# Score products of a token layer: 128 contracted rows for one head, or 32 rows for each of two heads back to back

### What is the reference?

```python
k_top = max(1, int(L * TOP_FRAC))                  # 102
q, k, v = split_heads(x @ q_w + q_b), split_heads(x @ k_w + k_b), split_heads(x @ v_w + v_b)
_, top_idx = jax.lax.top_k(jnp.sum(q * q, axis=-1), k_top)
...
scores = jnp.einsum('bhld,bhmd->bhlm', q * mask, k) * scale
probs = jax.nn.softmax(scores, axis=-1)
attn = jnp.einsum('bhlm,bhmd->bhld', probs, v)
...
h1 = _layernorm(x + attn_out, ln1_g, ln1_b)
ff = jax.nn.relu(h1 @ f1_w + f1_b) @ f2_w + f2_b
h2 = _layernorm(h1 + ff, ln2_g, ln2_b)
# then fused = h2 + attn_out, a convolution over tokens, relu, and the max of token pairs
```

### What was edited?

A score product takes only the 32 rows in which the queries of its head pair (`h // 2`) lie, and two heads from neighbouring pairs, so of different 32-row strips, are issued one behind the other into the two banks. Heads are taken in the order 0, 2, 1, 3, 4, 6, 5, 7. A pair of scores waits for the exponentials of both heads before it. The turning of the probabilities and the sum over values each move one step later.

```diff
+        ORDER = (0, 2, 1, 3, 4, 6, 5, 7)
+        QUAD = 32
...
-                def score(u, p, h):
-                    if h == 0:
+                def score_pair(u, p, n):
+                    if n == 0:
                         pe.wait_ge(q_diag_ready[u], p + 1)
                         pe.wait_ge(kT_ready[u], p + 1)
-                    if h >= 2:
-                        pe.wait_ge(probs_ready[u], START + H0 * p + h - 1)
-                    nc.tensor.matmul(bank[u][h % 2][0:TOP, :], q_diag[u][:, h, :], kT[u][:, :],
-                                     start=True, stop=True).then_inc(scores_done[u], 1)
+                    else:
+                        pe.wait_ge(probs_ready[u], START + H0 * p + n)
+                    for k in range(2):
+                        h = ORDER[n + k]
+                        own = slice(h // 2 * QUAD, (h // 2 + 1) * QUAD)
+                        nc.tensor.matmul(bank[u][k][0:TOP, :], q_diag[u][own, h, :], kT[u][own, :],
+                                         start=True, stop=True).then_inc(scores_done[u], 1)
...
                     for s in range(H0 + 2):
-                        if a and s < H0:
-                            score(*a, s)
+                        if a and s < H0 and s % 2 == 0:
+                            score_pair(*a, s)
                         if a and s == 1:
                             mean_value(*a)
-                        if a and 1 <= s <= H0:
-                            turn_probs(*a, s - 1)
                         if a and s >= 2:
-                            sum_values(*a, s - 2)
+                            turn_probs(*a, s - 2)
+                        if a and s >= 3:
+                            sum_values(*a, s - 3)
...
                     if a:
+                        sum_values(*a, H0 - 1)
                         place_outputs(*a)
...
-                    for s in range(H0 + 1):
+                    for s in range(H0 + 2):
+                        if a and s >= 2:
+                            copy_probsT(*a, s - 2)
                         if a and s < H0:
                             raise_scores(*a, s)
                         if a and s == 1:
                             copy_mean(*a)
-                        if a and s >= 1:
-                            copy_probsT(*a, s - 1)
```

More of the change, by code:

```diff
@@ L546, in turn_probs, with sum_values @@
                     ins.then_inc(probs_turned[u], 1)
-                def sum_values(u, p, h):
-                    if h == 0:
+                def sum_values(u, p, n):
+                    if n == 0:
                         pe.wait_ge(mean_ready[u], p + 1)
-                    pe.wait_ge(probsT_ready[u], START + H0 * p + h + 1)
+                    pe.wait_ge(probsT_ready[u], START + H0 * p + n + 1)
+                    h = ORDER[n]
                     for t in range(LT):
                         ins = nc.tensor.matmul(bank[u][3][0:TOP, h * (HD0 + 1):(h + 1) * (HD0 + 1)],
-                                               probsT[u][:, h % 2, t, :], v1[u][:, t, h, :],
+                                               probsT[u][:, n % 2, t, :], v1[u][:, t, h, :],
                                                start=(t == 0), stop=(t == LT - 1))
@@ L669, in copy_mean, with raise_scores @@
                     nc.scalar.copy(v_mean[u][:, :], bank[u][3][:, 0:D]).then_inc(mean_ready[u], 1)
[L671 to L676, removed]
+                def raise_scores(u, p, n):
+                    act.wait_ge(low_ready[u], H0 * p + n + 1)
+                    if n >= 2:
+                        act.wait_ge(probs_turned[u], START + H0 * p + n - 1)
+                    h = ORDER[n]
+                    nc.scalar.activation(probs[u][0:TOP, n % 2, :], bank[u][n % 2][0:TOP, :], ACT.Exp,
                                          bias=low[u][0:TOP, h:h + 1], scale=-1.0).then_inc(probs_ready[u], 1)
@@ L780, in spread_queries, with least_score @@
                         ALU.mult).then_inc(q_diag_ready[u], 1)
-                def least_score(u, p, h):
-                    dve.wait_ge(scores_done[u], H0 * p + h + 1)
-                    nc.vector.tensor_reduce(low[u][0:TOP, h:h + 1], bank[u][h % 2][0:TOP, :], AX.X,
+                def least_score(u, p, n):
+                    dve.wait_ge(scores_done[u], H0 * p + n + 1)
+                    h = ORDER[n]
+                    nc.vector.tensor_reduce(low[u][0:TOP, h:h + 1], bank[u][n % 2][0:TOP, :], AX.X,
                                             ALU.min).then_inc(low_ready[u], 1)
```

### What does the profiler show before the change?

The page is one execution under the profiler, slowest core; times in us unless marked ns, Lnnn a source line. Parts: engine busy times, 40 slices in busy tenths (PEclk is TensorE's granted clock), DMA queues, the critical chain, the costliest instruction groups (busy, mean ns, idle before and its releaser), DMA issues. The chain is left out here.

```text
span 5618.0 us, 79109 instructions
## 1 busy us (share of the span) xinstructions
PE 4528.3 (81%) x24971; PEld 3264.4 (58%) x24972; DVE 3337.5 (59%) x8190; ACT 2076.9 (37%) x4348; POOL 1367.4 (24%) x1446
## 2 busy tenths in 40 slices
PE   4688888888868888888841465688779999999999
PEld 4455556555636666666631354577746666666666
DVE  6455555555534544545447912666678777877787
ACT  2233333233325555555510221222244444444444
POOL 0444444444423233332220066122200000000000
PEclk9988989888978888888755576799989999999999
DMA  4100000000000000000012044000010000000000
GB/s 120 31 13 12 16 13 13 12 12 16 5 9 1 0 0 0 0 0 0 0 30 67 1 89 99 27 0 0 1 48 5 3 4 2 4 2 4 2 4 4
DMA packets 152416, 94.38 MB, mean 17 GB/s; under 512 B 25962, under 2 KB 141642, under 8 KB 152266
## 3 DMA queue, kind: packets, MB, share of 16 engines
q1 hardware_dynamic: 130890, 80.76, 5.1%
q0 software_dynamic: 21376, 12.08, 1.9%
HBM read 62.17 MB, written 30.44 MB: 16 GB/s over the span
## 5 line engine op out<-in xcount | busy, mean ns | idle before, releaser
L2865 ACT CAST f_hidden_hi<-f_work 128x512 fp32r<-128x512 f32 x544 | 337.9, 621 | 712.6 <-PE f_ps_out L2766 684.8
L3019 DVE TENSOR_TENSOR f_hidden_lo<-f_work,f_hidden_hi 128x512 fp32r<-128x512 f32 x544 | 375.4, 690 | 161.3 <-ACT f_hidden_hi L2865 159.5
L2764 PE MATMUL f_ps<-f_nT_hi,f_w_hi 128*128 128x512 f32 x1088 | 434.8, 400 | 5.6 <-DVE f_spread L3075 5.6
L2765 PE MATMUL f_ps<-f_nT_lo,f_w_hi 128*128 128x512 f32 x1088 | 431.5, 397 | 0.0
L2766 PE MATMUL f_ps<-f_nT_hi,f_w_lo 128*128 128x512 f32 x1088 | 429.8, 395 | 0.0
L1221 ACT ACTIVATE w_probs<-w_masked,w_bias,w_root 128x128 f32<-128x128 f32 (+1 forms) x512 | 275.7, 539 | 380.2 <-DVE w_bias L1315 380.2
L3028 DVE TENSOR_TENSOR f_work<-f_work,f_ps 128x512 f32<-128x512 f32 x512 | 348.5, 681 | 87.9 <-ACT f_work L2873 58.4
L3032 DVE TENSOR_TENSOR f_work<-f_work,f_ps_comb 128x512 f32<-128x512 f32 x512 | 351.8, 687 | 60.1 <-DVE f_work L3028 3.3
L676 ACT ACTIVATE t_probs<-t_bank,t_low 102x512 f32<-102x512 f32 x256 | 175.9, 687 | 470.2 <-DVE t_low L785 470.2
L2873 ACT ACTIVATE f_work<-f_ps 128x512 f32<-128x512 f32 x544 | 325.8, 599 | 63.2 <-PE f_ps L2766 41.9
L1311 DVE CUSTOM_DVE_ANT_0 w_masked<-w_bank,w_win_mask 128x128 f32<-128x128 f32 (+1 forms) x512 | 163.0, 355 | 309.1 <-PE w_bank L1129 273.7
(11 more groups left out here) (403 smaller groups left out, 10623.1 us busy)
## 6 DMA issues: line engine op xcount, KB each, us to landing
q_xT<-in_xT SPq DMA_DIRECT2D x32, 256.0 KB, 2.8
q_rows<-q_q SPq DMA_DIRECT2D x32, 256.0 KB, 2.8
t_xT<-in_xT SPq DMA_DIRECT2D x32, 256.0 KB, 2.7
t_x<-in_x SPq DMA_DIRECT2D x32, 256.0 KB, 3.1
sum<-r_zeros SPq DMA_DIRECT2D x16, 512.0 KB, 5.9
e_sums<-sum SPq DMA_DIRECT2D x16, 512.0 KB, 4.0
e_w_up<-in_L_ffn_W_up SPq DMA_DIRECT2D x32, 170.5 KB
t_q_top<-q_rows,t_top_col POOLq DMA_INDIRECT x272
```

What stands on the lines that cost most here:

```text
L2764: nc.tensor.matmul(dst, w[0][:, c, :], x[0][:, :], start=start, stop=False)
L2765: nc.tensor.matmul(dst, w[0][:, c, :], x[1][:, :], start=False, stop=False)
L2865: nc.scalar.copy(hidden_part[c % 2][0][:, :], hidden[c % 2]).then_inc(parts_hi, 1)
L3019: nc.vector.tensor_tensor(hidden_part[c % 2][1][:, :], hidden[c % 2], plain(hidden_part[c % 2][0][:, :]), ALU.subtract).then_inc(parts_lo, 1)
```

### How fast was the old version?

| what | before |
|---|---|
| time, median of 3 runs | 5615.13 us (5614.44 to 5619.15) |
| span of the profiled execution | 5618.0 us |
| TensorE busy | 4528.3 us (81%) |
| VectorE busy | 3337.5 us (59%) |
| ScalarE busy | 2076.9 us (37%) |
| score products, all (L534, 512 instructions) | 262.9 us busy |
| least scores (L785, 256) | 175.9 us busy |
| exponentials of the scores (L676, 256) | 175.9 us busy |

### What happened to the run time?

New time over old: 1.0115, so slower.

| | before | after |
|---|---|---|
| time, median (range) | 5615.72 us (5614.44 to 5619.15) | 5691.68 us (5644.43 to 5699.97) |
| ratio after / before | | 1.0115, 95% interval 1.0096 to 1.0135 |
| span of the profiled execution | 5618.0 us | 5685.6 us |
| mean granted clock of TensorE, whole program | 0.865 | 0.818 |
| one turn of the token layer, mean of 31 | 43.73 us | 46.05 us |

The change makes the kernel slower by 1.15%, by the ratio over all runs; the medians lie 76 us apart (1.35%), because one of the four executions after took 5644.43 us and the other three 5687.94 to 5699.97 us. A turn is taken from one `t_z` (the sum that ends attention) to the next. The first stands at 210.1 us before and 209.3 us after, the thirty-second at 1565.8 and 1636.8: 31 turns, 2.32 us longer each by these times, 72 us in all.

The account below looks back on a forecast made before the run. TensorE was taken to bound the turn's middle, and a chain from score to division the heads behind it; a division about 0.5 us earlier over 32 turns gave 16 us, so 5598 us, range 5570 to 5632 us.

Parts of the forecast that it names:

- a granted clock of 0.88 in the turn: Token-layer turn of 43.95 us: TensorE busy 37.27 us at a granted clock of 0.88, read from the profile before.
- on balance the down product ends some 0.6 us earlier: Middle of the turn: two score pairs and one value sum fewer, one score product more, shift down's end 0.6 us.
- three slots for four: Score pairs: first head's second instruction runs beside second head's first, saving about 0.43 us per pair.
- take back part of the gain behind `down`: Behind down: last pair awaits both previous exponentials, its second least score queues behind layer-norm statistics; no separate size given.
- so does the division: End of the heads' chain: the division comes about 0.5 us earlier, like the last exponential; later stages hang on it.
- the way to the other side: Score strips don't overlap; waiting for both exponentials moves the last one some 0.4 us later per turn: about 5628 us.

### Why was the prediction wrong?

It forecast 5598 us, a gain of some 16 us; the kernel took 5691.68 us.

**The step that failed: the clock was taken as given.** The forecast read a granted clock of 0.88 in the turn and summed all durations as they stood, without a term for a change of the clock, so that "on balance the down product ends some 0.6 us earlier". In the trace after, `down` (the second product of the feed-forward) starts 2.0 us later relative to the turning of h1 (11.70 us instead of 9.71). The main cause of the measured loss is that TensorE's clock falls to 1.2 GHz in the wait for h1, early in every turn: the overlapped products finish sooner, a turning of probabilities that used to fill the wait now comes behind it, the wait grows from 0.80 to 2.21 us, and the first pair of scores uses 32 rows instead of 128. What runs next takes nearly twice as long, 2.04 us for a pair of scores instead of 1.10. With 1.8 us of repeated mean products over all 128 rows put into that wait, and nothing else altered, `down` starts 0.9 us earlier than before, near the forecast, and the kernel took 5601.77 us: 0.37% less than the kernel before, where the change takes 1.15% more, so some 85 us less than the change.

**The overlap was under-sized.** The forecast let only one of a pair's two instructions overlap, three slots for four. All four overlapped pairwise, 1.10 us instead of 1.96. That gain is real where the clock holds: with the wait filled the ratio to before was 0.9963, with the same order and no overlap (products over all 128 rows) it was 1.0041. The difference, 0.78%, is some 44 us. Of it 34 us lie between the turning of h1 and `down`, where both run at the full clock (8.78 us a turn against 9.85, in 32 turns); the rest lies behind `down`, where their clocks differ.

**The division was taken to follow the last exponential.** The forecast let the new order take back part of the gain behind `down`, had the last exponential 0.5 us earlier "and so does the division", and let the turn go with the division. Measured from the start of the turn, averaged over 31 turns, the last exponential came 2.0 us later with the change; in the kernel with the filled wait it came 1.1 us earlier than before, and still the division came 1.1 us later. From the last exponential to the division it is 3.3 us before, 5.2 us with the change and 5.5 us with the filled wait. With 128 rows in the new order the last exponential stays where it was, the division comes 1.5 us later, and the kernel took 5645.68 us, 0.41% or 23 us more than before: the last two scores are issued together, and turnings and small sums alone follow, in which the clock falls while the old order still had it at 1.00. The last two value sums alone took 2.83 us there, against 1.64. Nor does the turn go with the division: with the change the division comes 3.9 us later and the turn is 2.3 us longer, as the stretch behind the division took 1.6 us less.

**The sum.** Order +23 us, overlap with all that hangs on it -44 us, and from the filled wait (0.9963) to the change (1.0115) another 1.5% or 85 us: together +64 us, against 1.15% of 5616, 65 us. These are three steps between four kernels, so they add up by construction; what each is put down to rests on the traces.

**What the forecast named as the way to the other side,** no overlap at all and 5628 us, didn't come about: the overlap came fully, and the time still went beyond the range. Its price was too low as well: with pairs that can't overlap the kernel took 5645.68 us over 128 rows, and over 32 rows 5838.34 us, where the clock in the token layer was 0.75 instead of 0.85.

**What stays open:** how much of the fall at h1 is the shorter busy time and how much the fewer rows. Both bear on it: filled for the same time over 32 rows the kernel took 5628.84 us and the fall stayed in 5 of 31 turns, filled over 128 rows 5601.77 us and in none. Where only some turns have the fall, they come at a regular spacing: every fifth turn with that fill, three of four from the twelfth on with 32 rows in the old order, two of three from the third on with pairs in one strip. So it isn't chance from turn to turn; what the spacing follows, no run here shows. Nor do the runs tell the rows apart from the small delay that a change between 32 and 128 rows brings.

### What carries over to other kernels?

Work taken out of TensorE just ahead of a wait can cost more than it saved: before counting a saving, look which waits it widens and which products run behind them, and price those at the half clock as a second case. Where a trace shows a stage near the full clock, test a shorter or narrower product together with harmless repeated work in the wait: if more work makes the kernel faster and the profile shows the clock back at full, it is the clock. Where a new order puts the last dense products earlier, ask what TensorE still has to run behind them: here it was small sums that then ran at the half clock. That dense products spread up to the stage's end would avoid this, no run here tried.

### What did the runs show of the hardware?

- Two fp32 products over 32 rows each, in different strips and into different banks, overlap fully: four instructions in 1.10 us, as long as one such product alone, against 1.96 us over 128 rows and 1.96 us for two products over 32 rows in the same strip. The Trainium skill, "TensorE: Matmul & The Clock Gate", states both halves, in Part 3 that products in different 32-row tiles run at the same time, and under "Why this matters for your kernels" that a single product over 32 rows takes the same time as one over 128; the trace agrees with those numbers.
- A product over all rows that follows one over 32 rows starts later: in the old order the turning of probabilities starts 1.03 us behind a score over 32 rows (793.98 to 795.01) and 0.85 us behind one over 128 (787.96 to 788.81), 0.18 us more. The Trainium skill, "TensorEngine Tiling (Array Packing)", Key Properties, says that a change of tiling mode drains TensorE; these 0.18 us fit it, and no run here measured it apart.
- The granted clock fell although TensorE was as busy by the profile ahead of the fall (it waited 0.81 us for h1, against 0.80): with the old order and 32 rows it was 0.79 in the token layer, with 128 rows 0.89. The Trainium skill, "TensorE: Matmul & The Clock Gate", Part 1, says that the clock is set by how busy the engine has been; here rows made a difference that busy time doesn't show.
- In the kernel before, two small VectorE operations of the division chain took 0.91 and 1.17 us while GpSimd had two 128x512 operations under way (810.07 to 812.60); after, with these two behind GpSimd's last operation (it ended at 842.34), they took 0.29 and 0.23 us. In the turn compared, the stretch from the division to the next `t_z` (the sum that ends attention) fell from 13.76 to 12.16 us, and 1.56 us of that lie in this chain. No run here took GpSimd's operations away to test it.
